# A group's sums wait for two batches of gathers past its own in place of three

## The edit

AHEAD goes from 3 to 2. The sums of a group then wait for batch m + 2. What hangs on the constant follows: the bound in the check, the width of the window of groups in which the degrees are counted (NEAR, 48 blocks to 40), the number of steps in the loops of the convolutions (FULL, 23 turns to 24), and the steps of attention at which sums, selection matrices and results come (each one step earlier).

```diff
-AHEAD = 3
+AHEAD = 2
 BACK = 3
 TP = NT // 4
 EARLY = NT - NIT
 NEAR = (BACK + AHEAD) * GB
 S4 = 4
 FULL = (NIT - AHEAD) // S4
...
-            return {CONV_GATE: 5, FIRST: 1, ATT_RES: 7}.get(k, 2)
+            return {CONV_GATE: 5, FIRST: 1, ATT_RES: AHEAD + 4}.get(k, 2)
...
-            nc.gpsimd.iota(near_base, [[GB, NIT], [0, U]], base=-(BACK - 1) * GB, channel_multiplier=0, ...)
+            nc.gpsimd.iota(near_base, [[GB, NIT], [0, U]], base=-(AHEAD - 1) * GB, channel_multiplier=0, ...)
...
-                live, m, q8, turn = at8(n, u, it, 5, NG)
+                live, m, q8, turn = at8(n, u, it, AHEAD + 2, NG)
                 if live:
                     after(dve, "a_sum", k, m, 2)
                     nc.vector.tensor_tensor(sel32[:, q8 % 2].rearrange("p (b k) n -> p k b n", k=2),
...
-                    base = (t // U - BACK + 1) * GB
+                    base = (t // U - AHEAD + 1) * GB
                     for h in range(2):
                         a, b = max(base, h * NBLK // 2), min(base + NEAR, (h + 1) * NBLK // 2)
```

More of the change, by code:

```diff
@@ L610, in _ @@
             nc.gpsimd.iota(tiles_p[:], [[TP, 4]], base=0, channel_multiplier=1, allow_small_or_imprecise_dtypes=True).then_inc(s["iota"], 1)
-            nc.gpsimd.iota(near_base, [[GB, NIT], [0, U]], base=-(BACK - 1) * GB, channel_multiplier=0, allow_small_or_imprecise_dtypes=True).then_inc(s["iota"], 1)
+            nc.gpsimd.iota(near_base, [[GB, NIT], [0, U]], base=-(AHEAD - 1) * GB, channel_multiplier=0, allow_small_or_imprecise_dtypes=True).then_inc(s["iota"], 1)
             nc.gpsimd.iota(tile0[:], [[U, NG], [0, GB]], base=0, channel_multiplier=0, allow_small_or_imprecise_dtypes=True).then_inc(s["iota"], 1)
```

## What the kernel has to compute

```python
h = jnp.maximum(_layernorm(x, axis=-1), 0.0)
x = x + _L0_gnn_ref(h, ...)        # two GCN convolutions, then a gate
h = jnp.maximum(_layernorm(x, axis=-1), 0.0)
x = x + _L1_gnn_ref(h, ...)        # two GCN convolutions
h = jnp.maximum(_layernorm(x, axis=-1), 0.0)
x = x + _L2_gnn_ref(h, ...)        # edge attention, summed by src
h = jnp.maximum(_layernorm(x, axis=-1), 0.0)
x = x + _L3_gnn_ref(h, ..., 4)     # four rounds: convolution, layer norm, scale

# a convolution, with deg the number of edges into a node plus one
msg = (h @ W)[src] * (dinv[src] * dinv[dst])[:, None]
out = segment_sum(msg, dst) + own_term + b
```

## Where the time went without the edit

| what | value |
|---|---|
| timed, median of 3 | 6633.16 us (6629.04 to 6645.10) |
| profiled execution, its own time | 6656.71 us |
| its span | 6655.0 us |
| granted TensorE clock, mean | 0.908 |
| busy: TensorE / its weight loads | 5437.5 us (82%) / 5219.2 us (78%) |
| busy: VectorE / ScalarE / GpSimd | 5183.5 (78%) / 4113.6 (62%) / 4572.5 us (69%) |
| chain that ended last, by engine | POOL 34%, DMA 18%, issue 16%, DVE 14%, PE 14% |
| chain, costliest lines | DMA into the ring 16%, POOL L640 15%, POOL L651 11%, PE L1678 10% |

### Profiler output for the unedited kernel

How to read it: one execution, slowest core, us unless ns; L and a number is a source line. 1 busy time by engine, 2 the same in 40 slices (tenths; PEclk the granted TensorE clock), 3 DMA queues, 4 the chain that set the end, 5 groups by cost and what they waited for, 6 DMA issues and landing times.

```text
span 6655.0 us, 163917 instructions
## 1 busy us (share of the span) xinstructions
PE 5437.5 (82%) x44500; PEld 5219.2 (78%) x44501; DVE 5183.5 (78%) x8444; ACT 4113.6 (62%) x7445; POOL 4572.5 (69%) x4327
## 2 busy tenths in 40 slices
PE   5555699799997998888577778699979979996887
PEld 4344699799997997888577777689979969996887
DVE  8899355499996554999588788678868868886898
ACT  2378344499995443555244444389979979994554
POOL 2888777677644776776477777477757757776773
PEclk9777899899998999999677776699989989998999
DMA  1277566476664665887333333355645545564665
GB/s 53 89 264 264 147 178 179 139 220 217 213 205 153 178 178 150 244 244 242 101 103 104 103 101 101 101 154 169 169 130 168 168 134 162 170 171 141 197 200 173
DMA packets 668130, 1094.42 MB, mean 164 GB/s; under 512 B 137070, under 2 KB 138502, under 8 KB 667928
## 3 DMA queue, kind: packets, MB, share of 16 engines
q1 hardware_dynamic: 529944, 962.81, 43.4%
q0 software_dynamic: 137984, 129.13, 12.1%
HBM read 705.25 MB, written 386.18 MB: 164 GB/s over the span
## 4 chain that ended last, share of the span: by engine, by line
POOL 34%; DMA 18%; issue 16%; DVE 14%; PE 14%; ACT 2%; DVEq 1%; SPq 0%; POOLq 0%; ACTq 0%
DMA ring<-table,src_row 16%; POOL ring L640 15%; POOL ring L651 11%; PE pC L1678 10%; POOL sorted_d L655 7%; PE pB L1697 2%; DVE z L1296 2%; DVE z L1300 1%; DVE mean L1332 1%; DMA sel_room<-sel_d 1%; DVE asum L1287 1%; DVE xc L1334 1%; PE pA L1687 1%; ACT sel L764 1%; DVE xnew L1323 1%
## 5 line engine op out<-in xcount | busy, mean ns | idle before, releaser
L640 POOL DMA_INDIRECT ring<-table,src_row x3136 | 3216.2, 1026 | 1427.2 <-issue 805.3
L1678 PE MATMUL pC<-ring,sel 128*128 x25088 | 2986.9, 278 | 532.6 <-DMA ring<-table,src_row 328.7
L1678 PEld LDWEIGHTS pC<-ring,sel 128*128 128x128 f32 x25088 | 2888.6, 193 | 658.7 <-issue 641.8
L764 ACT CAST sel<-sel_room 128x2048 f32<-128x2048 uint8 x784 | 1482.7, 1891 | 449.8 <-DMA sel_room<-sel_d 246.5
L1287 DVE TENSOR_TENSOR asum<-pC,own 128x512 f32<-128x512 f32 x784 | 536.4, 684 | 658.4 <-PE pC L1678 655.8
L786 ACT COPY aT<-pA 128x512 f32<-128x512 f32 x784 | 446.2, 569 | 581.4 <-PE pA L1687 579.3
L655 POOL DMA_INDIRECT sorted_d<-kept x392 | 590.0, 1505 | 237.8 <-issue 125.9
L1296 DVE TENSOR_TENSOR z<-pB,dinv 128x512 f32<-128x512 f32 x784 | 540.0, 689 | 260.4 <-PE pB L1697 254.1
L780 ACT ACTIVATE tnew<-xc,dinv 128x64 f32<-128x64 f32 x2352 | 591.6, 334 | 1.6 <-DVE xc L1352 1.6
L651 POOL DMA_INDIRECT ring<-table,src_key x392 | 382.2, 975 | 209.2 <-issue 119.2
L802 ACT ACTIVATE sq<-xc 128x512 f32<-128x512 f32 x294 | 185.3, 630 | 518.5 <-DVE xc L1334 518.4
(11 more groups left out here) (259 smaller groups left out, 7371.9 us busy)
## 6 DMA issues: line engine op xcount, KB each, us to landing
table<-tnew SPq DMA_DIRECT2D x882, 256.0 KB
sel_room<-sel_d SPq DMA_DIRECT2D x784, 256.0 KB
own<-table SPq DMA_DIRECT2D x784, 256.0 KB
xres<-xnew SPq DMA_DIRECT2D x294, 256.0 KB
xt<-xres SPq DMA_DIRECT2D x294, 256.0 KB
xt<-in_x SPq DMA_DIRECT2D x196, 256.0 KB
ring<-table,src_row POOLq DMA_INDIRECT x3136
sel_d<-sel_room SPq DMA_DIRECT2D x98, 256.0 KB, 2.0
```

The lines of the kernel that those rows point to most:

```text
L640: pool.indirect_dma_start(ring[:, (b % RB) * U + j, :], None, table[k - 1], bass.IndirectOffsetOnAxis(ap=row["src"][:, b * U + j:b * U + j ...
L764: nc.scalar.copy(sel32[:, q % 2].rearrange("p k n -> p (k n)"), sel[:, q].rearrange("p k n -> p (k n)")).then_inc(s["f_sel"], 1)
L1678: ins = nc.tensor.matmul(pC[q % 2][:, j * D:j * D + width], sel32[:, q % 2, 2 * j + e, :], columns[:, bass.ds(spot[2 * j + e], width)], st ...
```

## Timing with the edit

Change in run time: -0.86%.

| what | before | after |
|---|---|---|
| timed, median of 8 runs each | 6643.00 us (6629.04 to 6656.35) | 6584.86 us (6558.37 to 6618.01) |
| ratio after / before, 95% interval | | 0.9914 (0.9894 to 0.9933) |
| span of the profiled execution | 6655.0 us | 6577.0 us |
| granted clock, mean | 0.908 | 0.909 |

The change makes the kernel faster by 0.86%: 57 us of 6643, with an interval of 45 to 70 us. 46 us were predicted (6587 from 6633.16). The two profiled executions differ by 78 us; single executions of the changed kernel spread over 60 us, so the spans of two profiles alone would overstate the change.

The account below looks back on a forecast made before the run. Passes do not overlap and are bound inside by gathers or group work, so gains lie at nine passes' edges: 20 + 21.5 + 8.7 = 50 us, less 4 us, giving 6587 us from 6633.16, range 6572 to 6612.

Parts of the forecast that it names:

- The pace inside a pass: Inside each pass gathers or TensorE's and VectorE's work per group set the pace; neither gets cheaper, gains only at the edges.
- 20 us for four passes paced by gathers: End of CONV_A and the three middle rounds: one group of sums fewer after the last gather, 4 x 5.0 us.
- 21.5 us for four paced by groups: Start of CONV_GATE, CONV_B, CONV_RES and LAST: first sums need three batches, not four; 6.3 + 3 x 5.06 us.
- 8.7 us for attention: End of attention, bound by eight gathers a batch: one of the last sums, 8.67 us apart, goes.
- 4 us for passes in which another wait takes over: Deduction of 4 us from the 50 us summed over the passes, in case another wait takes over.
- 5.0 us for each pass paced by gathers: End of CONV_A and each middle round: two groups follow the sums the last gather releases, not three; 5.0 us each.
- 6.3 us for CONV_GATE: Start of CONV_GATE: first sums wait one batch less, estimated as five indirect DMAs of 1.27 us, 6.3 us.
- 5.06 us for CONV_B: Start of CONV_B, counted as paced by the groups: first sums wait one batch of four gathers less, 5.06 us.
- 5.06 us for CONV_RES: Start of CONV_RES, counted as paced by the groups: first sums wait one batch of four gathers less, 5.06 us.
- 5.06 us for LAST: Start of LAST, counted as paced by the groups: first sums wait one batch of four gathers less, 5.06 us.
- The narrower window of degrees: Counting of degrees: saves VectorE and TensorE a little beside a chain of GpSimd scatters, so counted as nothing.
- The way to the other side: Earlier sums stall more, clock stays lower longer: 104 us lost against 50, time 6687 us; slower given 0.04.

## Review

### Why the prediction was right in its sum, and where its terms missed

**The main cause** is one batch less of lag: a group's sums wait for two batches of gathers past its own in place of three, and every pass pays such a batch once, because passes do not overlap. In a pass that is paced by the gathers it is paid at the end: three groups of sums followed the last gather's landing in place of four, 18.3 us in place of 22.9 us after the last gather in CONV_A. In a pass that is paced by the work on the groups it is paid at the start: the first sums came 16.5 us after the first gather in place of 21.4 to 21.6 us. That this is the cause is shown by two tests. The kernel before with four batches in its convolutions was 46 us slower (28 to 65), with five groups of sums behind the last gather of CONV_A. In a pair of kernels the scale was left out of the three middle rounds (VectorE's products with gamma and sums with beta, L1351 and L1352), so that their gathers took the same time with three and with two batches (503 to 506 us); the kernel with two was 51 us faster by the times and 56 us by the profiles. Of these 56 us, 4.4 are a narrower window in the sorting and 7.7 come in LAST after its first sums; the other 44 came with the shorter lag. The change itself measured 57 us (45 to 70).

**The pace inside a pass was said to stay, and the gains to lie at the edges.** It did in CONV_A: 79 gathers in 100 us before and after. In two of the middle rounds it did not: the gathers of ROUND_A and ROUND_C took 511.7 and 511.9 us in the profile of the changed kernel, 528.0 and 525.0 in that of the kernel before. The prediction had nothing for this.

**The sum** had 20 us for four passes paced by gathers, 21.5 us for four paced by groups and 8.7 us for attention, less 4 us for passes in which another wait takes over, 46 in all. The total was near; the single terms were less so.

- 5.0 us for each pass paced by gathers (CONV_A and the three middle rounds): 4.0 us in CONV_A; in the rounds the tail, the time from the last gather to the last sums, gave 4.2 to 4.6 us each. In the pair without the scale the rounds became 2.7, 5.5 and 6.1 us shorter. Right in kind and nearly in size.
- 6.3 us for CONV_GATE: its first sums did come 6.3 us sooner after the first gather, but the pass ended only 2.2 us shorter (1.9 us in the pair without the scale). Some of the start was given back: 5.8 us of lead were left at the 16th group and 2.8 us at the last, at 7.98 and 8.01 us a group between them. What makes the groups a little slower there isn't settled.
- 5.06 us for CONV_B: counted on the wrong side. Its first sums wait for VectorE, which is still turning the sorted edges into columns, in both kernels. The timeline before, then after:

```profile
2098.30 0.57 DVE L1114 TENSOR_TENSOR src_key<-bits 128x392 int32<-128x392 int32 x1
2098.40 4.84 PE L1678 MATMUL pC<-ring,sel 128*128 x21 [5.02 <-DVE bits L1113]
```

```profile
2088.06 0.57 DVE L1114 TENSOR_TENSOR src_key<-bits 128x392 int32<-128x392 int32 x1
2088.16 4.20 PE L1678 MATMUL pC<-ring,sel 128*128 x18 [5.03 <-DVE bits L1113]
```

  The first sums came 0.5 us sooner after the first gather; the pass gained 2.5 us, 1.9 us of them in its tail. So here another wait did take over, as the 4 us taken off allow for.
- 5.06 us for CONV_RES: 6.4 us, and 4.3 us in the pair without the scale.
- 5.06 us for LAST: 11.3 us, and 12.8 us in that pair. 5.0 us of it are the first sums. The rest comes early in the pass: by the 32nd group the changed kernel was 9.1 us ahead of the kernel before. TensorE's granted clock doesn't explain it here. The first 100 us from the first sums on, before, then after:

```profile
6044.80:6144.80 100.00, 87.47 (x715) 85.21 (x715) 73.72 (x122) 47.66 (x58) 77.45 (x74) 0.94 0.55 156
```

```profile
5973.30:6073.30 100.00, 89.34 (x728) 86.93 (x728) 75.14 (x124) 48.05 (x58) 77.74 (x74) 0.94 0.55 156
```

  The mean clock is 0.94 (1.00 is 2.4 GHz) in both, with 715 and 728 matmuls. In the pair without the scale it rose with the shorter lag, from 0.94 to 0.98, with 714 and 758 matmuls. So the clock may be a part of the 7.7 us there, which wasn't tested, and what gave the 6 us here stays open.
- 8.7 us for attention: its tail became 8.9 us shorter (65.2 to 56.3 us). In the profile of the changed kernel its gathers took 5.4 us longer, 1006.0 us; with attention alone changed they took 998.1 us and the pass was 12.2 us shorter.

**One term was left out.** The narrower window of degrees was said to save nothing, because a chain of GpSimd's scatters was thought to set the end of the sorting. VectorE's work was in it too: its operation L941 went from 942 ns to 810 ns, 25 times, so 3.3 us, and its work behind the sorting (the clearing of the ring) began at 212.3 us in place of 215.6. The scatters beside it became shorter by as much, 3.95 and 3.30 us where they had taken 4.08 and 3.43. By form, between 120 and 205 us, before and after:

```profile
L941 DVE TENSOR_TENSOR pay_in<-aT,iota_b 128x768 bf16<-128x768 f32 x18 | 17.0, 942 | 0.0
```

```profile
L941 DVE TENSOR_TENSOR pay_in<-aT,iota_b 128x640 bf16<-128x640 f32 x19 | 15.4, 810 | 0.0
```

CONV_A began at 695.9 to 696.6 us in every profile with the narrow window, and at 700.0 to 700.8 us in those with the wide one. The misses partly cancelled: CONV_GATE and CONV_B gave 7 us less than counted, LAST and the window 10 us more. That the total came so near is in part luck.

**The way to the other side**, sums that stall more and hold the clock at its lower level, did not happen. The mean clock was 0.908 and 0.909, and over the first 100 us of sums in LAST it was 0.94 in both.

**What isn't settled** is whether the shorter lag also favours the fast pace of the rounds' gathers. With the scale in place, three of six rounds with two batches ran at 512 us, and one of nine with three or four batches was near it (514 us). The strict claim, that the lag sets the pace, fell; a leaning is possible. With four batches the gathers of CONV_A were slower too, 510.6 us in place of 502.7. Such a leaning would explain why the measured 57 us are more than the 51 us at equal pace, but the interval (45 to 70 us) doesn't need it.

### What to carry to other kernels

Where stages can't overlap, each pays the full lead of its pipeline once: the distance between a producer's batch and the first consumer that may use it can be worth up to the number of stages times one batch, although no pace changes. Here nine passes gave 44 us in place of the 50 by that count, as CONV_GATE and CONV_B gave about 2 us each. Find for each stage on which side it pays, at the tail when the producer sets the pace and at the start when the consumer does, and look there for a second wait that ends just as late, as the column work did at the start of CONV_B. A small size that hangs on the same constant (here a window 8 blocks narrower) can be worth as much as one stage.

### What the runs showed of the hardware

An indirect DMA's instruction on GpSimd, 0.94 us with 0.30 us between two, grew in ROUND_A to as much as 1.4 us beside two-operand operations of VectorE out of SBUF; the longest rows go with L1351 and L1352, in which both operands are fp32 in SBUF and one is broadcast. L1298 and L1350, which are of the same kind, ran beside gathers of 1.17 us but also beside many of 0.94 us, so the overlap alone isn't enough. Leaving L1351 and L1352 out took a round's gathers from 525 to 530 us down to 503 to 506. The Trainium skill, SBUF — State Buffer, section "SBUF: two separate sides", says that VectorE and GpSimd share a pair of SBUF ports under an exclusive lock, which the one that starts first keeps for its whole instruction, and that an operation of VectorE with two SBUF inputs takes it only against an operation of GpSimd that reads SBUF. The rows agree in part. The gathers, which take their row numbers from a tile in SBUF, sped up when nothing but VectorE's work was removed; but in the kernel before a gather that took 1.22 us began 0.44 us before an L1351 that ran its usual 0.69 us, so it wasn't the later of the two that waited.

The pace of a gather-bound pass took two values in the same program. Batches of four came 5.2 us or 5.4 us apart in the middle rounds, and a round mostly kept to one of them once begun. That the gathers and VectorE's operations hold each other in step is argued from this, not tested. By an estimate, three rounds that all fall to one side or the other, 16 us each (528 against 512), make 48 us; that would be most of the 60 us over which single executions of the changed kernel spread.
